# The sort of a two-layer graph network: order of its six tables, and squeezes of nine steps

## The chip, the cores and the metric

The kernel runs on one core of a Trainium2 chip. The metric is the device time of one launch in microseconds (us), as the median of several runs; lower is better. The core has five engines with queues of their own: TensorE (PE in the profile, with PEld for its weight loads), VectorE (DVE), ScalarE (ACT), GpSimd (POOL) and SyncE (SP, which here only issues transfers).

## The reference

There are 50000 nodes with 256 features and 75000 edges: 12500 random pairs in both directions and one loop edge `(i, i)` per node, all sorted by destination. Two residual blocks follow each other:

```python
_loop = jnp.arange(50000); src = concatenate([_s, _d, _loop]); dst = concatenate([_d, _s, _loop])
_o = jnp.argsort(dst, stable=True); src, dst = src[_o], dst[_o]

h = relu(layernorm(x));  x = x + attention(h)          # q[src].k[dst] per edge, softmax over the edges of a dst, v[src]
h = relu(layernorm(x));  x = x + three_layers(h)       # agg = segment_sum(h[src], dst) / deg; z = agg @ Wl + b + h @ Wr; ...
```

The loop edge is the last edge of its node. A node's number of links is the number of its other edges; most nodes have none or one, and the largest has six.

## The kernel before

The kernel first sorts the nodes by their number of links, so that later stages treat nodes without links ("lone") apart from linked ones and gather only as many neighbours as a node has. `program` (L3043) calls in order: `place_nodes` (the sort), `prepare` (weights, and the columns of indices read back from the sorted table), `attend` (attention of the linked nodes), `lone_chain` (everything of the lone nodes, and the places of the neighbours of the others), `link_layers` (three layers of the linked nodes). Each of these is a block: no engine starts the next one before all engines have finished it. After the sort each engine reads a flag; if the flag is 0, a general path for any graph is run in place of the regular one.

Only `place_nodes` is touched. Each of 128 partitions holds 586 edges in a row (`EC`). All of the arithmetic is VectorE's, as one chain: the helper `then` makes each instruction wait for the one before. Its parts, in the order of before:

- Up to L355 the loop edges are found, the links counted and one word written for each node. `squeeze(WE, 10)` (L356) packs the words of a partition together. `squeeze(width, bits)` runs `bits` steps; step b moves every word by 2^b positions if bit b of its distance is set, with four instructions over the whole width (L339 to L343). Ten steps cover a distance up to 1023, nine up to 511. `rest` clears what lies behind.
- L360 to L404 make five masks `has[k]` (0, 1, 2, 3, and 4 or more links), their running sums `inc[k]`, and the first place of each class in each partition (`start`, `lead`, `chunk`, `stop`, `last`), with two small matmuls for the sums over partitions.
- Class 0 (L475 to L480): `pack`, `squeeze(544, 10)`, `unpack`, `send`. Class 1 (L482 to L488) likewise, with `attach`.
- The nodes of two and more links are packed into `multi_w` (`squeeze(512, 9)`, L490 to L499), and then classes 2, 3 and 4 are cut from it (L516 to L522) with short squeezes of 128 or 136 columns.
- The table of places (which place each node has, L524 to L534) is number 5 (`K`), sent last. It reads `inc[k]` and `has[k]` of all classes.
- The checks (L537 to L554) fill columns of `bad`; their sum goes through a matmul of one column and becomes the flag (L556).

`send(k)` calls `merge(k)`, which writes the addresses `where_i[k]` and the data `put[k]` and raises `list_ready`. GpSimd waits for `list_ready` once per table, in the order of the tuple `ORDER`, and then issues that table's scatters (L226), each of 128 rows, one issue per chunk: 12 for class 0, 7 for class 1, 8 for class 2, 16 for class 3, 8 for class 4 and 16 for the table of places, 67 in all. At last it waits until all have landed. TensorE's one matmul per merged table (L249) follows `ORDER` too. VectorE must compute the tables in the order of `ORDER`, since both other engines count.

Of the kernel before, what the change touches and what calls it, by code (L numbers as in the profile page):

```python
# [8 lines left out]
ALU = mybir.AluOpType  # L9
# [3 lines left out]
P = 128  # L13
# [99 lines left out]
def place_nodes(nc, pl, con, src, dst, order, place_of):  # L113


    EC = pl.EC
    WN, GN = 512, 32
    NET = EC + GN + 512
    LISTS = ((0, 32, 12), (1, 32, 7), (2, 8, 8), (3, 1, 16), (4, 1, 8))
    K = len(LISTS)  # L120
    ROWG = ([g for _, g, _ in LISTS] + [GN])
    NB = 5 + 2 * K
    with ExitStack() as ctx:
        def sb(n, s, d=F32):
            return ctx.enter_context(nc.sbuf_tensor("srt_" + n, s, d))
# [6 lines left out]
        col, e1, part = sb("col", [P, 640]), sb("e1", [P, EC]), sb("part", [P, 1])  # L132
        loop, tmp, seen = sb("loop", [P, EC]), sb("tmp", [P, EC]), sb("seen", [P, EC + 1])
# [5 lines left out]
        field = sb("field", [P, WN], I32)  # L139
        deg, at, fl, word = sb("deg_n", [P, WN]), sb("at", [P, WN]), sb("fl", [P, WN]), sb("word", [P, EC])  # L140
        has = [sb(f"has{k}", [P, WN]) for k in range(K)]
        multi, inc = sb("multi", [P, WN]), [sb(f"inc{k}", [P, WN]) for k in range(K)]
        inc_m, place = sb("inc_m", [P, WN]), sb("place", [P, WN])
        count, base, total = sb("count", [P, K + 1]), sb("base", [P, K + 1]), sb("total", [P, K + 1])
        first, small = sb("first", [P, K + 1]), sb("small", [P, K + 1], I32)
        start, start_i = sb("start", [P, K + 1]), sb("start_i", [P, K + 1], I32)
# [24 lines left out]
        lists_out, sums_ready, sums_up = sem("lists_out"), sem("sums_ready"), sem("sums_up")  # L171
        block = ctx.enter_context(nc.Block())

        ORDER = (0, 1, 2, 3, 4, 5)
        MERGED = [k for k in ORDER if ROWG[k] > 1]

        @block.sync
# [77 lines left out]
        def _(dve):  # L255
            n = [0]

            def then(ins):

                n[0] += 1  # L260
                ins.then_inc(step, 1)
                dve.wait_ge(step, n[0])
# [72 lines left out]
            def squeeze(width, bits):  # L335

                for b in range(bits):
                    k = 1 << b
                    then(V.tensor_scalar(bit[:, 0:width], net[:, 0:width], 31 - b, 31,  # L339
                                         ALU.logical_shift_left, ALU.arith_shift_right))  # L340
                    then(V.tensor_tensor(hit[:, 0:width], bit[:, 0:width], net[:, 0:width], ALU.bitwise_and))
                    then(V.tensor_tensor(net[:, 0:width], net[:, 0:width], hit[:, 0:width], ALU.bitwise_xor))
                    then(V.tensor_tensor(net[:, 0:width], net[:, 0:width], hit[:, k:width + k], ALU.bitwise_or))  # L343

            def rest(width):

                then(V.memset(hit[:, width:NET], 0))
# [5 lines left out]
            then(V.scalar_tensor_tensor(out=word[:], in0=links[:], scalar=float(1 << 20), in1=word[:],  # L353
                                        op0=ALU.mult, op1=ALU.add))
            then(V.tensor_tensor(net[:, GN:WE], word[:], loop[:], ALU.mult))  # L355
            squeeze(WE, 10)  # L356
            V.tensor_copy(node_w[:], net[:, 0:WN])
            rest(WN)

# [46 lines left out]
            def pack(k, column, rank_in, mine, grow, w):  # L406

                V.tensor_scalar(tmp[:, 0:w], rank_in, lead[:, k:k + 1], None, ALU.add)
                then(V.tensor_scalar(word[:, 0:w], col[:, 0:w], 1.0, grow + 1.0, ALU.mult, ALU.add))
                then(V.tensor_tensor(word[:, 0:w], word[:, 0:w], tmp[:, 0:w], ALU.subtract))  # L410
                then(V.scalar_tensor_tensor(out=word[:, 0:w], in0=column, scalar=1024.0, in1=word[:, 0:w],
                                            op0=ALU.mult, op1=ALU.add))
                then(V.tensor_tensor(net[:, grow:grow + w], word[:, 0:w], mine, ALU.mult))

            def attach(high, mine, grow, w, at_bit):

                then(V.tensor_tensor(word[:, 0:w], high, mine, ALU.mult))
                then(V.tensor_copy(field[:, 0:w], word[:, 0:w]))
                then(V.tensor_scalar(field[:, 0:w], field[:, 0:w], at_bit, None, ALU.logical_shift_left))
                then(V.tensor_tensor(net[:, grow:grow + w], net[:, grow:grow + w], field[:, 0:w], ALU.bitwise_or))  # L420
# [49 lines left out]
            def send(k):  # L470
                if ROWG[k] > 1:
                    dve.sem_inc(head_ready, 1)
                merge(k)

            pack(0, col[:, 0:WN], inc[0][:], has[0][:], 32, WN)  # L475
            then(V.memset(net[:, 0:32], 0))
            squeeze(WN + 32, 10)
            rest(WN)
            unpack(0, 384, 0)
            send(0)  # L480

            pack(1, col[:, 0:WN], inc[1][:], has[1][:], 32, WN)  # L482
            then(V.memset(net[:, 0:32], 0))
            attach(fl[:], has[1][:], 32, WN, 19)
            squeeze(WN + 32, 10)
            rest(WN)
            unpack(1, 224, 19)
            send(1)  # L488

            then(V.tensor_scalar(word[:, 0:WN], col[:, 0:WN], 513.0, 1.0, ALU.mult, ALU.add))  # L490
            then(V.tensor_tensor(word[:, 0:WN], word[:, 0:WN], inc_m[:], ALU.subtract))
            then(V.tensor_tensor(net[:, 0:WN], word[:, 0:WN], multi[:], ALU.mult))
            then(V.scalar_tensor_tensor(out=fl[:], in0=deg[:], scalar=1024.0, in1=fl[:], op0=ALU.mult, op1=ALU.add))
            attach(fl[:], multi[:], 0, WN, 18)
            then(V.memset(net[:, WN:WN + 32], 0))
            squeeze(WN, 9)
            then(V.tensor_copy(multi_w[:], net[:, 0:P]))
# [2 lines left out]

            M = slice(0, P)
            then(V.tensor_scalar(field[:, M], multi_w[:], 18, None, ALU.logical_shift_right))
            then(V.tensor_copy(fl[:, M], field[:, M]))
            then(V.tensor_scalar(field[:, M], multi_w[:], 28, None, ALU.logical_shift_right))
            then(V.tensor_copy(deg[:, M], field[:, M]))
            then(V.tensor_scalar(field[:, M], multi_w[:], 14, 23, ALU.logical_shift_left, ALU.logical_shift_right))
            then(V.tensor_copy(at[:, M], field[:, M]))
            V.tensor_scalar(at[:, 128:256], deg[:, M], 2.0, None, ALU.is_equal)
            V.tensor_scalar(at[:, 256:384], deg[:, M], 3.0, None, ALU.is_equal)
            then(V.tensor_scalar(at[:, 384:512], deg[:, M], 3.5, None, ALU.is_gt))  # L510
            for j in range(3):
                mine = at[:, 128 + 128 * j:256 + 128 * j]
                ins = V.tensor_tensor_scan(valid[:, 128 + 128 * j:256 + 128 * j], zero[:, M], mine, 0.0, ALU.add, ALU.add)
            then(ins)
            for j, k in enumerate((2, 3, 4)):
                mine, grow = at[:, 128 + 128 * j:256 + 128 * j], 8 if k == 2 else 0  # L516
                then(V.memset(net[:, 0:P + 8], 0))
                pack(k, at[:, M], valid[:, 128 + 128 * j:256 + 128 * j], mine, grow, P)
                attach(fl[:, M], mine, grow, P, 19)
                squeeze(P + grow, 8 if k == 2 else 7)  # L520
                unpack(k, ROWG[k] * chunks[k], 19)
                send(k)  # L522

            for k in range(K):  # L524
                then(V.tensor_scalar(word[:, 0:1], start[:, k:k + 1], -1.0, None, ALU.add))
                if k == 0:
                    then(V.scalar_tensor_tensor(out=place[:], in0=inc[k][:], scalar=word[:, 0:1], in1=has[k][:],
                                                op0=ALU.add, op1=ALU.mult))
                else:
                    then(V.scalar_tensor_tensor(out=inc[k][:], in0=inc[k][:], scalar=word[:, 0:1], in1=has[k][:],  # L530
                                                op0=ALU.add, op1=ALU.mult))
                    then(V.tensor_tensor(place[:], place[:], inc[k][:], ALU.add))
            then(V.tensor_copy(item[K][:, :, 0], place[:]))
            send(K)  # L534
            V.tensor_copy(con["first_place"][:], place[:, 0:1])

            for k in range(K + 1):  # L537
                j = 2 + 2 * k
                g = ROWG[k]
                V.tensor_scalar(bad[:, j:j + 1], stop[:, k:k + 1], g * chunks[k] + 0.5, None, ALU.is_gt)  # L540
                if g > 1:
                    then(V.tensor_scalar(tail[:], lead[:, k:k + 1], 0.5, None, ALU.is_gt))
                    then(V.scalar_tensor_tensor(out=bad[:, j + 1:j + 2], in0=stop[:, k:k + 1], scalar=g - 0.5, in1=tail[:],
                                                op0=ALU.is_lt, op1=ALU.mult))
            V.tensor_scalar(bad[:, NB - 1:NB], inc_m[:, WN - 1:WN], P + 0.5, None, ALU.is_gt)
            limits = ((0, pl.linked[0]), (1, pl.linked[1]), (2, pl.linked[2]), (3, pl.linked[3]))
            for k, quads in limits:
# [4 lines left out]
            then(V.tensor_scalar(tail[:], total[:, K:K + 1], float(pl.N), None, ALU.not_equal))  # L552
            then(V.tensor_tensor(bad[:, 0:1], bad[:, 0:1], tail[:], ALU.add))
            V.tensor_reduce(got[:], bad[:], AX.X, ALU.add).then_inc(sums_ready, 1)  # L554
            dve.wait_ge(sums_up, 1)
            V.tensor_scalar(con["flag"][:], ps_row[0:1, 0:1], 0.5, None, ALU.is_lt)  # L556

# [2546 lines left out]
```

## Time and profile before

| | us |
|---|---|
| median of 3 runs | 3871.41 (3869.13 to 3876.02) |
| the profiled execution | 3872.78 |
| its span in the profile | 3871.2 |
| DVE busy | 2802.9 (72%) |
| PE busy | 3036.6 (78%) |
| POOL busy | 2281.0 (59%) |
| ACT busy | 1705.9 (44%) |

The span runs from the first to the last instruction of the profile; 1.58 us of the execution lie around it. Busy shares are means over all five stages. For one stage the timeline must be read: it lists the instructions of an engine with their start, their duration and what the engine waited for before them.

### The profile page before, as it was taken

Reading aid. Unit: us, or ns where it says so; the run is one execution under the profiler, and the core shown is the slowest. Engines: PE = TensorE matmul, PEld = TensorE weight load, DVE = VectorE, ACT = ScalarE, POOL = GpSimd, SP = SyncE. Lnnn points to the kernel's source line nnn. Section 1 sums busy time; section 2 is a strip of 40 time slices with the busy share of each in tenths; the row PEclk is TensorE's granted clock in tenths of the full one; section 3 lists DMA queues with packets and bytes.
Section 4 is the critical chain, followed back from the end, with each engine's and each line's share of the span. In section 5 each row is a group of like instructions: output and inputs, shape, how many; then the busy total and the mean of one; then the engine's idle time right before and its main releaser. Section 6 shows DMA issues by size and latency. Waiting matters only on the chain. (4 is left out here: it accounts for less than half of the span.)

```text
span 3871.2 us, 61949 instructions
## 1 busy us (share of the span) xinstructions
PE 3036.6 (78%) x21791; PEld 2846.5 (74%) x21791; DVE 2802.9 (72%) x6339; ACT 1705.9 (44%) x3458; POOL 2281.0 (59%) x2214
## 2 busy tenths in 40 slices
PE   0003789899999993999999999967998898647673
PEld 0002677788888883999999999967988897646663
DVE  8963888888888885888988898745655565445442
ACT  0003355567777763555555555433434343212221
POOL 0244775445555514577777777367737772777772
PEclk9997899999999996999999999988999898878886
DMA  0002122123222223344444444357656674555551
GB/s 11 4 3 42 34 78 76 65 72 104 93 99 96 92 73 113 132 158 160 163 153 154 161 160 160 122 169 191 229 175 200 199 228 152 172 146 176 169 181 62
DMA packets 187345, 486.72 MB, mean 126 GB/s; under 512 B 65321, under 2 KB 70494, under 8 KB 187018
## 3 DMA queue, kind: packets, MB, share of 16 engines
q0 software_dynamic: 97152, 217.09, 19.5%
q1 hardware_dynamic: 89866, 265.43, 19.2%
q8 instruction: 187, 3.06, 0.3%
q14 instruction: 140, 1.15, 0.1%
HBM read 258.54 MB, written 228.26 MB: 126 GB/s over the span
## 5 line engine op out<-in xcount | busy, mean ns | idle before, releaser
L1880 POOL DMA_INDIRECT link_rows<-h_rows,row_at x672 | 720.3, 1072 | 320.0 <-issue 217.4
L1968 ACT ACTIVATE link_mean<-link_sm,inv_deg 128x256 f32<-128x256 f32 x480 | 204.9, 497 | 717.9 <-DVE link_sm L2006 717.9
L1675 DVE TENSOR_TENSOR lone_hT_lo<-lone_h,lone_hT_hi 128x512 fp32r<-128x512 f32 x464 | 314.7, 679 | 108.6 <-ACT lone_hT_hi L1584 108.6
L1525 PE MATMUL lone_z<-w_hi_s,lone_hT_lo 128*128 128x256 f32 x1392 | 392.9, 282 | 0.0
L1523 PE MATMUL lone_z<-w_hi_s,lone_hT_hi 128*128 128x256 f32 x1392 | 392.7, 282 | 0.0
L1524 PE MATMUL lone_z<-w_lo_s,lone_hT_hi 128*128 128x256 f32 x1392 | 392.6, 282 | 0.0
L2011 DVE TENSOR_TENSOR link_hT_lo<-link_h,link_hT_hi 128x512 fp32r<-128x512 f32 x240 | 165.4, 689 | 310.1 <-ACT link_hT_hi L1977 310.1
L1584 ACT CAST lone_hT_hi<-lone_h 128x512 fp32r<-128x512 f32 x464 | 264.1, 581 | 221.2 <-PE lone_h L1502 221.1
L1923 PE MATMUL link_a<-ident,link_mean 128*128 128x128 f32 x960 | 158.7, 292 | 252.4 <-ACT link_mean L1968 252.4
L860 POOL DMA_INDIRECT att_xo<-in_x,node x160 | 166.6, 1041 | 309.6 <-DVE att_x L1228 271.3
L1450 POOL DMA_INDIRECT out_x<-lone_x,node x232 | 230.1, 992 | 195.1 <-DVE lone_x L1701 142.0
L1441 POOL DMA_INDIRECT lone_x<-in_x,node x232 | 235.5, 1015 | 170.5 <-issue 147.6
L1923 PEld LDWEIGHTS link_a<-ident,link_mean 128*128 128x128 f32 x960 | 118.5, 150 | 262.9 <-ACT link_mean L1968 262.9
L875 POOL DMA_INDIRECT src_at<-in_src,edge_at x224 | 230.9, 1031 | 108.5 <-issue 108.5
L1933 PE MATMUL link_z<-w_hi_r,link_hT_lo 128*128 128x256 f32 x960 | 281.4, 293 | 0.0
L1932 PE MATMUL link_z<-w_lo_r,link_hT_hi 128*128 128x256 f32 x960 | 281.3, 293 | 0.0
L1931 PE MATMUL link_z<-w_hi_r,link_hT_hi 128*128 128x256 f32 x960 | 280.5, 292 | 0.0
L1931 PE MATMUL link_z<-w_hi_l,link_aT_hi 128*128 128x256 f32 x960 | 275.0, 286 | 0.0
L1524 PEld LDWEIGHTS lone_z<-w_lo_s,lone_hT_hi 128*128 128x128 f32 x1392 | 263.8, 190 | 14.5
L1932 PE MATMUL link_z<-w_lo_l,link_aT_hi 128*128 128x256 f32 x960 | 274.5, 286 | 0.0
L1933 PE MATMUL link_z<-w_hi_l,link_aT_lo 128*128 128x256 f32 x960 | 273.8, 285 | 0.0
L2006 DVE TENSOR_TENSOR link_sm<-link_hs,link_rows 128x1024 f32<-128x1024 f32 x120 | 146.2, 1219 | 168.2 <-DMA link_rows<-h_rows,row_at 168.2
(388 smaller groups left out, 10917.8 us busy)
## 6 DMA issues: line engine op xcount, KB each, us to landing
h_rows<-lone_rows SPq DMA_DIRECT2D x174, 512.0 KB, 3.2
link_hs<-h_rows SPq DMA_DIRECT2D x120, 512.0 KB, 4.9
h_rows<-link_res SPq DMA_DIRECT2D x80, 512.0 KB, 3.4
x_rows<-att_x SPq DMA_DIRECT2D x40, 512.0 KB, 2.9
h_rows<-att_ho SPq DMA_DIRECT2D x40, 512.0 KB, 4.4
link_xs<-x_rows SPq DMA_DIRECT2D x40, 512.0 KB, 5.3
link_rows<-h_rows,row_at POOLq DMA_INDIRECT x672
lone_x<-in_x,node POOLq DMA_INDIRECT x232
```

The costliest lines, as they stand in the source:

```text
L875: G.indirect_dma_start(out=con["src_at"][:, at:at + 1], out_offset=None, in_=src_rows, in_offset=bass.IndirectOffsetOnAxis(ap=con["edge_at ...
L1441: G.indirect_dma_start(out=xs[q % XR][:, t, :], out_offset=None, in_=x[:, :], in_offset=bass.IndirectOffsetOnAxis(ap=con["node"][:, at:at ...
L1523: nc.tensor.matmul(region, hT_hi[s.u][j][:, mine], hi[:, c, :], start=False, stop=False)
L1524: nc.tensor.matmul(region, hT_hi[s.u][j][:, mine], lo[:, c, :], start=False, stop=False)
L1525: ins = nc.tensor.matmul(region, hT_lo[s.u][j][:, mine], hi[:, c, :], start=False, stop=(t == 1 and c == C - 1))
L1584: nc.scalar.copy(hT_hi[s.u][j][:], ps_h[j][:, :]).then_inc(hi_ready, 1)
L1675: V.tensor_tensor(hT_lo[s.u][j][:], ps_h[j][:, :], hT_hi[s.u][j][:].bitcast(F32), ALU.subtract).then_inc(lo_ready, 1)
L1880: G.indirect_dma_start(out=rows[s % RS][:, t, :], out_offset=None, in_=h_rows[q.k][:, :], in_offset=bass.IndirectOffsetOnAxis(ap=con["row_ ...
L1923: ins = nc.tensor.transpose(ps_a[j][:, at:at + P], mean[q.n2][:, 2 * j + t, c * P:(c + 1) * P], con["ident"][:])
L1931: nc.tensor.matmul(region, v_hi[:, mine], hi[:, c, :], start=False, stop=False)
L1932: nc.tensor.matmul(region, v_hi[:, mine], lo[:, c, :], start=False, stop=False)
L1933: ins = nc.tensor.matmul(region, v_lo[:, mine], hi[:, c, :], start=False, stop=(end and c == C - 1))
```

## The change

- `ORDER` becomes `(5, 2, 3, 4, 0, 1)`: the table of places first, then the three short classes, then classes 0 and 1. VectorE's code is moved to match.
- The checks are computed behind class 4, ahead of classes 0 and 1. The read of their sum (the flag) stays at the end.
- The three squeezes of ten steps have nine (`BITS`), and three columns of `bad` are added that raise the flag's sum if a distance could pass 511.
- So that the moved parts don't overwrite what classes 0 and 1 still need, there are three new tiles (`multi_fl`, `multi_deg`, `multi_at`), and the table of places uses `tmp` in place of writing over `inc[k]`.

```diff
-    WN, GN = 512, 32
+    WN, GN, BITS = 512, 32, 9
...
-    NB = 5 + 2 * K
+    NB = 8 + 2 * K
...
+        multi_fl, multi_deg, multi_at = sb("multi_fl", [P, WN]), sb("multi_deg", [P, P]), sb("multi_at", [P, WN])
...
-        ORDER = (0, 1, 2, 3, 4, 5)
+        ORDER = (5, 2, 3, 4, 0, 1)
...
-            squeeze(WE, 10)
+            squeeze(WE, BITS)
...
-            pack(0, col[:, 0:WN], inc[0][:], has[0][:], 32, WN)
-            then(V.memset(net[:, 0:32], 0))
-            squeeze(WN + 32, 10)
-            rest(WN)
-            unpack(0, 384, 0)
-            send(0)
-
-            pack(1, col[:, 0:WN], inc[1][:], has[1][:], 32, WN)
-            then(V.memset(net[:, 0:32], 0))
-            attach(fl[:], has[1][:], 32, WN, 19)
-            squeeze(WN + 32, 10)
-            rest(WN)
-            unpack(1, 224, 19)
-            send(1)
...
             for k in range(K):
                 then(V.tensor_scalar(word[:, 0:1], start[:, k:k + 1], -1.0, None, ALU.add))
                 if k == 0:
                     then(V.scalar_tensor_tensor(out=place[:], in0=inc[k][:], scalar=word[:, 0:1], in1=has[k][:],
                                                 op0=ALU.add, op1=ALU.mult))
                 else:
-                    then(V.scalar_tensor_tensor(out=inc[k][:], in0=inc[k][:], scalar=word[:, 0:1], in1=has[k][:],
+                    then(V.scalar_tensor_tensor(out=tmp[:, 0:WN], in0=inc[k][:], scalar=word[:, 0:1], in1=has[k][:],
                                                 op0=ALU.add, op1=ALU.mult))
-                    then(V.tensor_tensor(place[:], place[:], inc[k][:], ALU.add))
+                    then(V.tensor_tensor(place[:], place[:], tmp[:, 0:WN], ALU.add))
             then(V.tensor_copy(item[K][:, :, 0], place[:]))
             send(K)
             V.tensor_copy(con["first_place"][:], place[:, 0:1])
+
+            then(V.tensor_scalar(word[:, 0:WN], col[:, 0:WN], 513.0, 1.0, ALU.mult, ALU.add))
...
+            squeeze(WN, 9)
...
+            for j, k in enumerate((2, 3, 4)):
...
+                squeeze(P + grow, 8 if k == 2 else 7)
+                unpack(k, ROWG[k] * chunks[k], 19)
+                send(k)
...
+            V.tensor_scalar(bad[:, NB - 2:NB - 1], stop[:, K:K + 1], EC + GN - (1 << BITS) + 0.5, None, ALU.is_lt)
+            for j, k in ((3, 0), (4, 1)):
+                then(V.tensor_tensor(tail[:], stop[:, K:K + 1], stop[:, k:k + 1], ALU.subtract))
+                then(V.tensor_scalar(bad[:, NB - j:NB - j + 1], tail[:], (1 << BITS) - 32.5, None, ALU.is_gt))
...
             V.tensor_reduce(got[:], bad[:], AX.X, ALU.add).then_inc(sums_ready, 1)
+
+            pack(0, col[:, 0:WN], inc[0][:], has[0][:], 32, WN)
+            then(V.memset(net[:, 0:32], 0))
+            squeeze(WN + 32, BITS)
+            rest(WN)
+            unpack(0, 384, 0)
+            send(0)
+
+            pack(1, col[:, 0:WN], inc[1][:], has[1][:], 32, WN)
+            then(V.memset(net[:, 0:32], 0))
+            attach(fl[:], has[1][:], 32, WN, 19)
+            squeeze(WN + 32, BITS)
+            rest(WN)
+            unpack(1, 224, 19)
+            send(1)
+
             dve.wait_ge(sums_up, 1)
             V.tensor_scalar(con["flag"][:], ps_row[0:1, 0:1], 0.5, None, ALU.is_lt)
```

## Rows read from the trace of the kernel before

**Rows 1.** Windows by stage: busy of each engine, granted clock, DMA share, GB/s.
```profile
0.00:295.45 295.45, 5.31 (x19) 4.10 (x19) 235.21 (x610) 0.00 (x0) 71.33 (x82) 1.00 0.02 6
326.89:1495.20 1168.31, 1027.20 (x5942) 886.40 (x5943) 965.45 (x2486) 710.22 (x1406) 638.80 (x627) 0.94 0.25 80
1495.20:2500.00 1004.80, 970.91 (x7786) 949.56 (x7785) 873.45 (x2216) 533.84 (x1059) 662.67 (x662) 0.98 0.44 151
2500.00:3871.00 1371.00, 1023.97 (x8020) 1000.95 (x8018) 713.58 (x986) 450.35 (x967) 908.21 (x844) 0.87 0.56 174
```

**Rows 2.** Timeline of POOL, the sort: start us, duration us, instruction, idle before.
```profile
127.81 1.14 POOL L226 DMA_INDIRECT node_order<-srt_put,srt_where_i  x1 [123.90 <-DVEq L444]
...
167.70 1.32 POOL L226 DMA_INDIRECT node_order<-srt_put,srt_where_i  x1 [23.78 <-DVEq L444]
...
175.95 0.97 POOL L226 DMA_INDIRECT node_order<-srt_put,srt_where_i  x1 [0.30 <-issue]
...
235.22 1.00 POOL L226 DMA_INDIRECT node_order<-srt_put,srt_where_i  x1 [5.28 <-DVE srt_put L434]
...
267.44 0.97 POOL L226 DMA_INDIRECT node_places<-srt_put_p,srt_where_i  x1 [0.30 <-issue]
...
286.60 0.97 POOL L226 DMA_INDIRECT node_places<-srt_put_p,srt_where_i  x1 [0.30 <-issue]
```

**Rows 3.** Timeline of DVE: end of the sort, first instruction of the next block.
```profile
262.00 0.15 DVE L535 CAST first_place<-srt_place 128x1 int32<-128x1 f32 x1
262.07 0.14 DVE L540 TENSOR_SCALAR srt_bad<-srt_stop 128x1 f32<-128x1 f32 x1
...
266.39 0.17 DVE L554 TENSOR_REDUCE srt_got<-srt_bad 128x1 f32<-128x15 f32 x1
266.84 0.15 DVE L556 TENSOR_SCALAR flag<-srt_ps_row 1x1 int32<-1x1 f32 x1 [0.28 <-PE srt_ps_row L252]
295.73 0.24 DVE L671 MEMSET src_at<- 128x224 int32 x1 [28.75 <-issue]
```

**Rows 4.** Timeline of ACT, next block's start, and ACT's reads of the flag.
```profile
295.45 1.28 ACT L645 ACT_TABLE_LOAD   x1 [295.45 <-PEq L123]
...
L85 ACTq TENSOR_LOAD <-flag x14: 275/278/478, 294.6 to 3865.2; - x14
```

**Rows 5.** The issues of L226, 262 to 290 us: duration min/median/max, landing.
```profile
L226 POOL DMA_INDIRECT node_places<-srt_put_p,srt_where_i x16: 971/972/975, 267.4 to 286.6; - x16
...
DMA to landing us min/median/max: 2.1/2.1/2.1
```

**Rows 6.** Timeline of DVE: a step of each squeeze begins, and what follows it.
```profile
65.29 0.48 DVE L339 TENSOR_SCALAR srt_bit<-srt_net 128x618 int32<-128x618 int32 x1
...
68.32 0.43 DVE L357 COPY srt_node_w<-srt_net 128x512 int32<-128x512 int32 x1
...
132.77 0.48 DVE L339 TENSOR_SCALAR srt_bit<-srt_net 128x544 int32<-128x544 int32 x1
...
135.60 0.44 DVE L339 TENSOR_SCALAR srt_bit<-srt_net 128x544 int32<-128x544 int32 x1
...
154.89 0.44 DVE L339 TENSOR_SCALAR srt_bit<-srt_net 128x544 int32<-128x544 int32 x1
...
157.65 0.44 DVE L339 TENSOR_SCALAR srt_bit<-srt_net 128x544 int32<-128x544 int32 x1
```

**Rows 7.** Timeline of DVE: the first instruction of each part of the sort.
```profile
89.53 0.49 DVE L408 TENSOR_SCALAR srt_tmp<-srt_inc,srt_lead 128x512 f32<-128x512 f32 x1
...
126.94 0.49 DVE L408 TENSOR_SCALAR srt_tmp<-srt_inc,srt_lead 128x512 f32<-128x512 f32 x1
...
167.02 0.43 DVE L490 TENSOR_SCALAR srt_word<-srt_col 128x512 f32<-128x512 f32 x1
...
219.37 0.17 DVE L517 MEMSET srt_net<- 128x136 int32 x1 [0.21 <-DVE srt_put L439]
...
234.42 0.17 DVE L517 MEMSET srt_net<- 128x136 int32 x1
...
249.62 0.14 DVE L525 TENSOR_SCALAR srt_word<-srt_start 128x1 f32<-128x1 f32 x1
```

**Rows 8.** Timeline of DVE: small instructions of the checks, each waiting for the last.
```profile
264.64 0.16 DVE L549 TENSOR_TENSOR srt_bad<-srt_bad,srt_tail 128x1 f32<-128x1 f32 x1
264.83 0.15 DVE L548 TENSOR_SCALAR srt_tail<-srt_first 128x1 f32<-128x1 f32 x1
265.02 0.16 DVE L549 TENSOR_TENSOR srt_bad<-srt_bad,srt_tail 128x1 f32<-128x1 f32 x1
```

**Rows 9.** The issues of L226, 219 to 262 us, beside busy DVE.
```profile
L226 POOL DMA_INDIRECT node_order<-srt_put,srt_where_i x28: 971/972/1397, 220.0 to 261.1; - x28
...
DMA to landing us min/median/max: 2.1/2.1/3.4
```

More of the change, by code:

```diff
@@ L473, in send @@
                 merge(k)
-            pack(0, col[:, 0:WN], inc[0][:], has[0][:], 32, WN)
-            then(V.memset(net[:, 0:32], 0))
-            squeeze(WN + 32, 10)
-            rest(WN)
-            unpack(0, 384, 0)
-            send(0)
-            pack(1, col[:, 0:WN], inc[1][:], has[1][:], 32, WN)
-            then(V.memset(net[:, 0:32], 0))
-            attach(fl[:], has[1][:], 32, WN, 19)
-            squeeze(WN + 32, 10)
-            rest(WN)
-            unpack(1, 224, 19)
-            send(1)
+            for k in range(K):
+                then(V.tensor_scalar(word[:, 0:1], start[:, k:k + 1], -1.0, None, ALU.add))
+                if k == 0:
+                    then(V.scalar_tensor_tensor(out=place[:], in0=inc[k][:], scalar=word[:, 0:1], in1=has[k][:],
+                                                op0=ALU.add, op1=ALU.mult))
+                else:
+                    then(V.scalar_tensor_tensor(out=tmp[:, 0:WN], in0=inc[k][:], scalar=word[:, 0:1], in1=has[k][:],
+                                                op0=ALU.add, op1=ALU.mult))
+                    then(V.tensor_tensor(place[:], place[:], tmp[:, 0:WN], ALU.add))
+            then(V.tensor_copy(item[K][:, :, 0], place[:]))
+            send(K)
+            V.tensor_copy(con["first_place"][:], place[:, 0:1])
             then(V.tensor_scalar(word[:, 0:WN], col[:, 0:WN], 513.0, 1.0, ALU.mult, ALU.add))
@@ L492, in _ @@
             then(V.tensor_tensor(net[:, 0:WN], word[:, 0:WN], multi[:], ALU.mult))
-            then(V.scalar_tensor_tensor(out=fl[:], in0=deg[:], scalar=1024.0, in1=fl[:], op0=ALU.mult, op1=ALU.add))
-            attach(fl[:], multi[:], 0, WN, 18)
+            then(V.scalar_tensor_tensor(out=multi_fl[:], in0=deg[:], scalar=1024.0, in1=fl[:], op0=ALU.mult, op1=ALU.add))
+            attach(multi_fl[:], multi[:], 0, WN, 18)
             then(V.memset(net[:, WN:WN + 32], 0))
@@ L502, in _ @@
             then(V.tensor_scalar(field[:, M], multi_w[:], 18, None, ALU.logical_shift_right))
-            then(V.tensor_copy(fl[:, M], field[:, M]))
+            then(V.tensor_copy(multi_fl[:, M], field[:, M]))
             then(V.tensor_scalar(field[:, M], multi_w[:], 28, None, ALU.logical_shift_right))
-            then(V.tensor_copy(deg[:, M], field[:, M]))
+            then(V.tensor_copy(multi_deg[:, M], field[:, M]))
             then(V.tensor_scalar(field[:, M], multi_w[:], 14, 23, ALU.logical_shift_left, ALU.logical_shift_right))
[L507 to L510, printed above, removed]
+            then(V.tensor_copy(multi_at[:, M], field[:, M]))
+            V.tensor_scalar(multi_at[:, 128:256], multi_deg[:, M], 2.0, None, ALU.is_equal)
+            V.tensor_scalar(multi_at[:, 256:384], multi_deg[:, M], 3.0, None, ALU.is_equal)
+            then(V.tensor_scalar(multi_at[:, 384:512], multi_deg[:, M], 3.5, None, ALU.is_gt))
             for j in range(3):
-                mine = at[:, 128 + 128 * j:256 + 128 * j]
+                mine = multi_at[:, 128 + 128 * j:256 + 128 * j]
                 ins = V.tensor_tensor_scan(valid[:, 128 + 128 * j:256 + 128 * j], zero[:, M], mine, 0.0, ALU.add, ALU.add)
@@ L515, in _ @@
             for j, k in enumerate((2, 3, 4)):
-                mine, grow = at[:, 128 + 128 * j:256 + 128 * j], 8 if k == 2 else 0
+                mine, grow = multi_at[:, 128 + 128 * j:256 + 128 * j], 8 if k == 2 else 0
                 then(V.memset(net[:, 0:P + 8], 0))
-                pack(k, at[:, M], valid[:, 128 + 128 * j:256 + 128 * j], mine, grow, P)
-                attach(fl[:, M], mine, grow, P, 19)
+                pack(k, multi_at[:, M], valid[:, 128 + 128 * j:256 + 128 * j], mine, grow, P)
+                attach(multi_fl[:, M], mine, grow, P, 19)
                 squeeze(P + grow, 8 if k == 2 else 7)
@@ L522, in _ @@
                 send(k)
[L524 to L529, printed above, removed]
-                    then(V.scalar_tensor_tensor(out=inc[k][:], in0=inc[k][:], scalar=word[:, 0:1], in1=has[k][:],
-                                                op0=ALU.add, op1=ALU.mult))
-                    then(V.tensor_tensor(place[:], place[:], inc[k][:], ALU.add))
-            then(V.tensor_copy(item[K][:, :, 0], place[:]))
-            send(K)
-            V.tensor_copy(con["first_place"][:], place[:, 0:1])
             for k in range(K + 1):
```

## The prediction

> **What bounds the kernel now.** I read the windows by stage first [rows 1]. The change touches only the sort, which fills the first 295.45 of 3871.2 us. There DVE is busy for 235.21 us, POOL for 71.33, PE for 5.31, and the DMA engines for 2% of the time. No later block can overlap with it, because every engine waits at the block's end; ACT's first instruction of the next block stands at 295.45 with an idle time of 295.45 before it [rows 4]. So a microsecond taken from the end of the sort is a microsecond off the kernel, if the later stages then run as they do now.
>
> The question is which engine ends the sort. In POOL's timeline [rows 2] the first issue of class 0 comes after 123.90 us of idling, and that of class 1 after 23.78 us more, both behind DVE (DVEq L444 is the signal that a table is ready). POOL is a follower that long. From 235.22 on it idles only by the 0.30 us that lie between any two issues: 16 issues of class 3, 8 of class 4 and 16 of the places stand in one queue, one each 1.28 us ((286.60 - 267.44)/15), to 286.60 + 0.97 = 287.57. DVE's timeline [rows 3] ends at 266.84 + 0.15 = 266.99 and then has 28.75 us of nothing. So two things stand one behind the other: DVE's chain until the short classes are ready, and then a queue of 40 issues on POOL which outlasts DVE by 20.58 us. The order of the tables is what puts the 40 cheap-to-compute issues at the end. Behind the last issue come 295.45 - 287.57 = 7.88 us to the next block: the last scatter lands 2.1 us after its issue [rows 5], at about 288.7, and the flag is read at 294.6 [rows 4].
>
> **The change, part by part.** I lay the measured parts of DVE's chain in the new order. Their lengths are differences of the starts in [rows 7], with the ends from [rows 3].
>
> Nine steps in place of ten. A step of the first squeeze is 68.32 - 65.29 = 3.03 us, one of 544 columns is 157.65 - 154.89 = 2.76 us [rows 6]. All three are in the chain, none beside other work: 3.03 + 2 x 2.76 = 8.55 us less. Nothing in a step depends on how many words move.
>
> The places move to the front. They need only `inc`, `has` and `start`, which stand at 89.53; that becomes 89.53 - 3.03 = 86.50. They take 262.00 - 249.62 = 12.38 us, so the table is ready at 98.88, and DVE goes on at 98.95 after the first place is copied (0.07 to the next start).
> The nodes of several links with class 2 take 219.37 - 167.02 = 52.35: ready at 151.30. Class 3 takes 234.42 - 219.37 = 15.05: 166.35. Class 4 takes 249.62 - 234.42 = 15.20: 181.55. The new tiles have the shapes of the old ones, so they cost nothing on DVE; the writes to `tmp` replace writes to `inc` one for one.
> The checks take 266.39 + 0.17 - 262.07 = 4.49 us. Added are one instruction that waits for nothing (0.07 to its successor, as between the first two of [rows 3]) and two pairs of waiting ones at 0.19 each [rows 8], 0.07 + 4 x 0.19 = 0.83. They end at 186.87. They are no shorter for being moved; what they leave is the way between the last list and the end, where in the kernel before they lay beside POOL's queue and cost nothing. Now all 5.32 us are ahead of the two large classes and on the path. PE's one-column matmul of the sums is far from both neighbours in its queue, and the flag at the end no longer waits for it.
> Class 0 takes 126.94 - 89.53 = 37.41, less 2.76: 34.65, ready at 221.52. Class 1 takes 167.02 - 126.94 = 40.08, less 2.76: 37.32, ready at 258.84.
>
> Then POOL. A table's first issue follows DVE's going on by 167.70 - 167.02 = 0.68 us [rows 2, 7] (0.87 for class 0). It issues the places from 99.6 to about 120, class 2 from 152.0 to 162.2, class 3 from 167.1 and class 4 behind it to 197.8, class 0 from 222.3 to about 238.4. Each queue is empty before the next large table is ready, class 0's by 20 us. So behind DVE only class 1 is left: seven issues from 259.52, 175.95 + 0.97 - 167.70 = 9.22 us long, to 268.74. That is the new end in place of 287.57: 18.83 us earlier. With the same 7.88 behind it the next block starts at 276.62.
>
> Where it goes: the 20.58 us that POOL outlasted DVE become 9.90 (0.68 + 9.22), and DVE's end moves from 266.56 (the checks' last) by -8.55 + 0.83 to 258.84. Roughly, 11 us come from the order and 8 from the three steps. What is late next is DVE's own chain.
>
> What the trace doesn't show, with bounds. DVE and POOL beside each other: before, 51 issues started while DVE had work left (all but the places), after it are 60. An issue beside the first 544-wide step of class 1 goes with 135.60 - 132.77 = 2.83 us in place of 2.76 [rows 6], so 0.07 for about two issues. Nine more cost 0.3 us, and the places' own five long instructions lose their neighbours, which gives about as much back: I take 0, bounds -0.3 and +0.9. POOL's last seven: at the fastest pitch 7 x 1.28 less the gap of 0.30 are 8.7, and if all were as slow as the slowest of [rows 9] (1.397 and a gap of 0.30) 11.9; DVE stands still by then, as it did for the 16 of [rows 5] which all took 0.97. I keep 9.22, bounds -0.5 and +2.7. The last landing took 2.1 for the places and up to 3.4 for others [rows 9]; the class 1 scatters carry 256 bytes a row in place of 128. I take 2.1, bounds 0 and +1.3.
>
> The Trainium skill speaks against overlapping the two. Its page SBUF — State Buffer, section "SBUF: two separate sides", holds that DVE's two-port instructions and GpSimd have one port pair under an exclusive lock, and that a DMA issued by GpSimd can wait for its descriptors five times as long (about 3100 ns against 620) beside a DVE copy. Here the longest of 28 issues beside a busy DVE took 1.397 us against a median of 0.972 [rows 9], so the trace bears out a small delay and not a fivefold one. Even by that rule the last seven issues keep their length, since DVE is done.
>
> Sum, against the profiled execution: 3872.78 - 18.83 = 3853.95. The median of the three runs stands 1.37 below that execution, so the same sum gives 3871.41 - 18.83 = 3852.58, which I forecast as 3852.6.
>
> **The rivals.**
> A. Slower: POOL's issues hold DVE. Some 28 issues get new neighbours (the 16 of the places beside the 512-wide squeeze, class 4's 8 and the last of class 3 beside the checks and class 0). If each stopped DVE for its whole 0.97 us, DVE's chain would be 27 us longer: 3852.6 + 27 = 3879.8. It takes the whole gain from 18.83/28 = 0.67 us an issue on, and is slower by over 0.2% only from 0.95 on. Against it: the 12 issues beside class 1's pack show 0.07 for two of them, and class 3's and class 4's parts agree within 0.15 us with very different neighbours [rows 7]. The skill's lock is this rule in its other direction. 2 in 100.
> B. It doesn't do what it says: a new check fires, or nine steps don't reach, and the general path runs. No row prices that path; it would begin after the sort's 277 us and be more work than the 3545 us of the regular one, so well above 3871. Counted from the reference's inputs (not from the trace), `stop` of all nodes is at least 382 in each partition where the check wants over 106.5, and its difference to the `stop` of classes 0 and 1 is at most 189 and 312 where it wants under 479.5. The distances then stay under 512. 1 in 100.
> C. The 28.75 us before DVE's next block [rows 3] are not POOL's doing but a fixed time behind DVE's end. Then the block starts at 258.99 + 28.46 = 287.45 and the gain is 8.0: 3863.4, within 0.2%. For it speaks only that 5.9 us between the last landing and the flag's read have no instruction in them; against it that POOL's wait for all scatters is written out and ends 7.88 before. 2 in 100.
> D. The later stages give it back. In the last one the granted clock is 0.87 and PE is busy for 1023.97 us [rows 1]; a clock 0.01 lower there would cost 12 us: 3864.4, no difference. Nothing there refers to the time since the start, and the tables hold the same numbers, so only chance speaks for it; the three runs lie within 6.9 us. 3 in 100.
>
> **How the numbers follow.** The forecast has 92 in 100. Its bounds add to -0.8 and +4.9 around 3852.6, and the runs before reach 2.3 below and 4.6 above their median; both at once are unlikely, so I take 3847 to 3860. That leaves out C and D (5 in 100), A and B (3) and the ends of the forecast's own case. What a measurement can tell from no change is 0.2%, 7.7 us, that is from 3863.7 on. Faster: the forecast, 0.92. Within 0.2%: C and D, 0.05. Slower: A and B, 0.03.
>
> **What would show it.** In the changed kernel's timeline of POOL the issues come in the order 16, 8, 16 and 8, 12, 7, with idle stretches near 32, 5, 24 and 21 us between the groups, and the last group ends near 268.7. DVE's squeezes of 618 and 544 columns have nine rows of each line. DVE's last list stands near 258.8, the next block's first instruction near 276.6, and every later stage keeps its length to within a few us: from the next block's start to the end it is 3871.2 - 295.45 = 3575.75 us before, and should be after. I am wrong on the sum if the last POOL issue is not class 1's or comes over 0.9 us behind DVE's list, on the tail if the gap of 7.88 us changes, on the chain if a part's length in the new order differs from its old one by over 0.5 us, and on rigidity if the stretch behind the sort is not 3575.75 within 4 us.

## The result and the profile after

The changed kernel takes 3849.65 us (median of five runs, 3847.81 to 3853.49) against 3871.41: ratio 0.9943 (95% interval 0.9928 to 0.9957). On a second chip, in the same rounds as two further kernels, it took 3851.25 against 3870.93: ratio 0.9949 (0.9937 to 0.9961). I had forecast 3852.6, and 18.8 us less than before; the two chips give 21.8 and 19.7 us less.

| us | before | after |
|---|---|---|
| profiled execution | 3872.78 | 3852.29 |
| span | 3871.2 | 3850.7 |
| last scatter's issue ends | 287.57 | 268.12 |
| next block's first instruction | 295.45 | 276.01 |
| from there to the span's end | 3575.75 | 3574.69 |

Windows by stage of the changed kernel (busy time of PE, PEld, DVE, ACT, POOL with counts, granted clock, DMA share, GB/s); the first answers to the first of [rows 1], with DVE busy for 227.77 us in place of 235.21:

```profile
0.00:276.01 276.01, 5.23 (x19) 4.09 (x19) 227.77 (x603) 0.00 (x1) 71.07 (x82) 1.00 0.02 6
276.01:1474.40 1198.39, 1034.68 (x5970) 890.66 (x5971) 980.69 (x2528) 721.82 (x1433) 641.27 (x625) 0.93 0.25 79
1474.40:3850.00 2375.60, 2000.61 (x15804) 1956.15 (x15802) 1587.09 (x3201) 984.10 (x2026) 1572.53 (x1508) 0.92 0.51 164
```

The timeline of POOL in the changed kernel answers to [rows 2] (start us, duration us, instruction, idle before):

```profile
99.72 1.35 POOL L227 DMA_INDIRECT node_places<-srt_put_p,srt_where_i  x1 [95.81 <-DVEq L445]
...
152.16 0.97 POOL L227 DMA_INDIRECT node_order<-srt_put,srt_where_i  x1 [31.43 <-DVEq L445]
...
167.20 1.00 POOL L227 DMA_INDIRECT node_order<-srt_put,srt_where_i  x1 [5.06 <-DVE srt_put L435]
...
222.19 0.99 POOL L227 DMA_INDIRECT node_order<-srt_put,srt_where_i  x1 [23.82 <-DVEq L445]
...
259.48 0.97 POOL L227 DMA_INDIRECT node_order<-srt_put,srt_where_i  x1 [21.03 <-DVEq L445]
...
267.15 0.97 POOL L227 DMA_INDIRECT node_order<-srt_put,srt_where_i  x1 [0.30 <-issue]
```

Read the idle times in the brackets. POOL now waits for DVE in front of every group but for the eight issues of class 4, which stand behind class 3's; the long queue of 40 is gone, and seven issues are left behind DVE's last table. The timelines of DVE and ACT at the end of the sort answer to [rows 3, 4]:

```profile
257.22 1.43 DVE L440 SCALAR_TENSOR_TENSOR srt_put<-srt_ps_next,srt_here,srt_item 128x64 int32<-128x64 f32 x7
258.80 0.15 DVE L562 TENSOR_SCALAR flag<-srt_ps_row 1x1 int32<-1x1 f32 x1
276.30 0.24 DVE L677 MEMSET src_at<- 128x224 int32 x1 [17.35 <-issue]
...
276.01 1.28 ACT L651 ACT_TABLE_LOAD   x1 [276.01 <-PEq L123]
```

DVE's rest before the next block has shrunk from 28.75 to 17.35 us.

### The profile page after: what moved, and what is told of

Same layout as the page of the kernel before. It is cut to its first block and busy times, and to the rows that moved or that the text cites. A ratio compares the mean times of both kernels' runs of the same rounds, so it can differ in the third digit from the quotient of the medians.

```text
span 3850.7 us, 61942 instructions
## 1 busy us (share of the span) xinstructions
PE 3040.5 (79%) x21791; PEld 2850.9 (74%) x21791; DVE 2795.5 (73%) x6332; ACT 1705.9 (44%) x3458; POOL 2284.9 (59%) x2214
## 3 DMA queue, kind: packets, MB, share of 16 engines
q14 instruction: 140, 1.15, 0.1%
## 5 line engine op out<-in xcount | busy, mean ns | idle before, releaser
L1937 PE MATMUL link_z<-w_hi_l,link_aT_hi 128*128 128x256 f32 x960 | 277.3, 289 | 0.0
L894 POOL DMA_INDIRECT att_xl<-in_x,src_at x224 | 227.0, 1014 | 68.3 <-issue 68.3
```

The lines of the kernel that those rows point to most:

```text
L1937: nc.tensor.matmul(region, v_hi[:, mine], hi[:, c, :], start=False, stop=False)
```

## The experiments

A run's total scatters by some microseconds, so the sharper measures are two marks in the trace that move together: when ACT first reads the flag, right after every engine has left the sort, and ACT's first instruction of the next block, 0.8 to 0.9 us later. The flag's read stands at 294.6 before [rows 4] and 275.2 after:

```profile
L85 ACTq TENSOR_LOAD <-flag x14: 276/278/477, 275.2 to 3844.9; - x14
```

All medians are of runs of the kernel with its own runs of the kernel before beside it.

### The three steps alone

```diff
 (the kernel before)
-            squeeze(WE, 10)
+            squeeze(WE, 9)
...
-            squeeze(WN + 32, 10)
+            squeeze(WN + 32, 9)
...
-            squeeze(WN + 32, 10)
+            squeeze(WN + 32, 9)
```

> The kernel before with nine steps in place of ten in its three long squeezes, nothing else (no new checks, old order). My theory (DVE's chain releases POOL's long queue, so a step taken out moves everything behind it): the next block starts 3.03 + 2 x 2.76 = 8.55 us earlier, at 286.9 in place of 295.45, and the median is 3871.4 - 8.55 = 3862.9. Rival (the steps lie beside POOL's queue of 40 issues, which ends the sort, and so cost nothing): the next block at 295.4, median 3871.4.

Measured: the next block starts at 286.57, 8.88 us earlier, against 8.55 expected; ratio 0.9983 (0.9974 to 0.9992), so 6.6 us of the total (3.1 to 10.1, which holds the 8.88). ACT's first instruction and the last issue of the unchanged queue in this kernel:

```profile
286.57 1.28 ACT L645 ACT_TABLE_LOAD   x1 [286.57 <-PEq L123]
...
277.72 0.97 POOL L226 DMA_INDIRECT node_places<-srt_put_p,srt_where_i  x1 [0.30 <-issue]
```

The last issue moved by 286.60 - 277.72 = 8.88 us. So the rival falls: although POOL's queue ended the sort, it started when DVE let it, and every step removed lies before that point.

### The order alone

```diff
 (the changed kernel)
-            squeeze(WE, BITS)
+            squeeze(WE, 10)
...
-            squeeze(WN + 32, BITS)
+            squeeze(WN + 32, 10)
...
-            squeeze(WN + 32, BITS)
+            squeeze(WN + 32, 10)
```

> The changed kernel with ten steps again, its new order and its checks kept. My theory (the two parts add): the next block starts at 276.0 + 8.55 = 284.6, median 3849.65 + 8.55 = 3858.2; so the order alone is worth 10.9 us. Rival (the order does it all, the steps are hidden): 276.0 and 3849.7.

Measured: the next block at 284.64, median 3858.35, ratio to before 0.9968 (0.9956 to 0.998).

```profile
284.64 1.28 ACT L651 ACT_TABLE_LOAD   x1 [284.64 <-PEq L123]
```

The order with its added checks is worth 295.45 - 284.64 = 10.8 us and the steps 284.64 - 276.01 = 8.6. The two single parts add up: 8.9 + 10.8 = 19.7, together 19.4. The rival, by which the order does it all, would have left the block at 276.0.

### The checks behind class 1

```diff
 (the changed kernel; the block of checks is moved, its text is the same)
             V.tensor_copy(con["first_place"][:], place[:, 0:1])
...
-            for k in range(K + 1):          # L524 to L544, down to
-                j = 2 + 2 * k
...
-            V.tensor_reduce(got[:], bad[:], AX.X, ALU.add).then_inc(sums_ready, 1)
             pack(0, ...)
...
             send(1)
+            for k in range(K + 1):
+                j = 2 + 2 * k
...
+            V.tensor_reduce(got[:], bad[:], AX.X, ALU.add).then_inc(sums_ready, 1)
             dve.wait_ge(sums_up, 1)
```

> The changed kernel with its checks put behind class 1, so that DVE computes them while POOL issues the last seven scatters. My theory (the sort ends 9 us behind DVE's last list, and what DVE does beside that is free): the block of 181.60 to 186.73 leaves the path, the next block starts at 276.0 - 5.1 = 270.9, median 3844.5. Rival 1 (DVE and POOL hold each other up at the shared port): the seven issues take up to 1.4 us in place of 0.97, the next block at up to 273.9, median 3847.5. Rival 2 (DVE's own end sets the block's end): no gain, 276.0 and 3849.7.

Measured: the next block at 271.14, 4.87 us earlier than in the changed kernel (5.1 expected). Its first median was 3847.16, its second 3846.97 (ratio to before 0.9938, 0.9926 to 0.995); in those second rounds the changed kernel stood at 3851.25. DVE's timeline and POOL's at the end of the sort:

```profile
252.37 1.43 DVE L440 SCALAR_TENSOR_TENSOR srt_put<-srt_ps_next,srt_here,srt_item 128x64 int32<-128x64 f32 x7 [0.27 <-DVE srt_where_i L432]
259.07 0.17 DVE L559 TENSOR_REDUCE srt_got<-srt_bad 128x1 f32<-128x18 f32 x1
259.52 0.15 DVE L562 TENSOR_SCALAR flag<-srt_ps_row 1x1 int32<-1x1 f32 x1 [0.28 <-PE srt_ps_row L253]
...
254.64 0.97 POOL L227 DMA_INDIRECT node_order<-srt_put,srt_where_i  x1 [21.25 <-DVEq L445]
...
262.29 0.97 POOL L227 DMA_INDIRECT node_order<-srt_put,srt_where_i  x1 [0.30 <-issue]
```

DVE writes the flag at 259.52, later than in the changed kernel (258.80), and yet the block ends almost 5 us sooner: rival 2 falls. The seven issues take 0.97 us beside the checks; rival 1 falls too. So the part of the change that put the checks ahead of the two large classes, taken by itself, costs 4.9 us.

### Class 0 last

```diff
 (the changed kernel)
-        ORDER = (5, 2, 3, 4, 0, 1)
+        ORDER = (5, 2, 3, 4, 1, 0)
...
-            pack(0, ...)  ...  send(0)      # and class 1 behind it
+            pack(1, ...)  ...  send(1)      # and class 0 behind it
```

> The changed kernel with classes 0 and 1 swapped, so that the last table has 12 issues in place of seven. DVE does the same work. My theory (behind DVE's last list only the last table's issues count, at 1.28 us each): 5 x 1.28 = 6.4 us later, the next block at 282.4, median 3856.0. Rival (the block's end stands at a fixed time behind DVE's end): 276.0 and 3849.7.

Measured: the next block at 282.33, 6.3 us later; median 3855.7, ratio to before 0.9966 (0.9952 to 0.998). DVE writes the flag at the same time as in the changed kernel:

```profile
258.76 0.15 DVE L562 TENSOR_SCALAR flag<-srt_ps_row 1x1 int32<-1x1 f32 x1
...
259.44 0.97 POOL L227 DMA_INDIRECT node_order<-srt_put,srt_where_i  x1 [25.31 <-DVEq L445]
...
273.48 0.97 POOL L227 DMA_INDIRECT node_order<-srt_put,srt_where_i  x1 [0.30 <-issue]
```

Twelve issues from 259.44 to 274.45 in place of seven from 259.48 to 268.12. With DVE's end the same, the block's end moved by what the last table's queue grew.

### The places issued twice

```diff
 (the changed kernel; behind the loop that issues a table's scatters)
+                if k == K:               # spare: a new tensor in DRAM for the second copy
+                    rows = spare.rearrange("(n g) w -> n (g w)", g=g)
+                    for c in range(chunks[k]):
+                        G.indirect_dma_start(out=rows, ...the same...).then_inc(lists_out, 16)
-            pool.wait_ge(lists_out, 16 * sum(chunks))
+            pool.wait_ge(lists_out, 16 * (sum(chunks) + chunks[K]))
```

> The changed kernel with the 16 scatters of the places issued a second time, into a spare table, right behind the first: 32 issues in a row beside DVE's long squeeze of the nodes with several links, ended long before class 2 is ready. It prices one issue beside a busy DVE. My theory (0.03 us of DVE's time an issue, from the 0.26 us by which this part became longer with nine more issues beside it): class 2's list 16 x 0.03 = 0.5 us later, the next block at 276.5, median 3850.2. Rival A (an issue holds DVE for its whole 0.97 us): 15.5 us later, the next block at 291.5, median 3865.2.

Measured: the next block at 278.12, later by 2.1 us and not 0.5; median 3859.16, ratio to before 0.9964 (0.9951 to 0.9977). The extra issues run from 121.42 to 141.97. DVE's timeline of the part beside them, from the end of the places to the start of class 3:

```profile
99.25 0.15 DVE L495 CAST first_place<-srt_place 128x1 int32<-128x1 f32 x1
...
104.48 0.43 DVE L348 TENSOR_SCALAR srt_bit<-srt_net 128x512 int32<-128x512 int32 x1
107.12 0.43 DVE L348 TENSOR_SCALAR srt_bit<-srt_net 128x512 int32<-128x512 int32 x1
...
128.23 0.23 DVE L504 COPY srt_multi_w<-srt_net 128x128 int32<-128x128 int32 x1
...
131.23 0.41 DVE L513 TENSOR_SCALAR srt_field<-srt_multi_w 128x128 int32<-128x128 int32 x1
...
133.83 0.53 DVE L417 TENSOR_SCALAR srt_tmp<-srt_valid,srt_lead 128x128 f32<-128x128 f32 x1
...
152.40 0.17 DVE L524 MEMSET srt_net<- 128x136 int32 x1 [0.21 <-DVE srt_put L448]
```

and the same ends in the changed kernel, with the copy behind the long squeeze:

```profile
98.85 0.15 DVE L487 CAST first_place<-srt_place 128x1 int32<-128x1 f32 x1
...
127.84 0.23 DVE L496 COPY srt_multi_w<-srt_net 128x128 int32<-128x128 int32 x1
...
151.53 0.17 DVE L516 MEMSET srt_net<- 128x136 int32 x1 [0.21 <-DVE srt_put L440]
```

The part takes 53.15 us in place of 52.68: 0.47 us for 16 issues, and rival A (0.97 each) falls. That is the expected 0.03 us an issue on the mean, but by luck: the 0.26 us from which I had taken this price turned out to be no price of issues (see the chain, part by part, below), and the mean hides where the 0.47 comes from. Up to the copy behind the long squeeze both kernels take 28.98 and 28.99 us, so the six extra issues beside it cost nothing: a 512-wide step beside issues takes 107.12 - 104.48 = 2.64 us, the same as one without neighbours. All of the 0.47 comes from the ten issues beside the short instructions behind it, nearly 0.05 each. Two of the lines above show it: 0.41 us where the changed kernel has 0.23, and 0.53 where it has 0.29.

The other 1.6 us are not DVE's work beside the issues. 0.40 stood there before the first of them, from DVE's wait for the loaded edges on (18.63 us against 19.02), and 1.28 came in the stretch between POOL's last issue (268.94) and the flag's read (277.3), which is 8.4 us here and 7.0 to 7.1 in the ten other traces. The last seven scatters land 2.1 to 2.2 us after their issue here too, so the growth lies behind the landing. Why it grew in this kernel, none of the runs tells; its number of scatters, 83, is the highest. The median is 15.2 us under its kernel before, where the changed kernel's is 19.7 to 21.8 under; 2.1 us of this is the sort's, and the rest lies within what the stretch behind the flag's read scatters by, which is the longest of all in this trace (below).

### Eight steps where they reach, and the checks last

```diff
 (the kernel with the checks last)
-            squeeze(WE, BITS)
+            squeeze(WE, 8)
...
-            squeeze(WN + 32, BITS)          # class 0 only
+            squeeze(WN + 32, 8)
...
-            ... EC + GN - (1 << BITS) + 0.5, None, ALU.is_lt)
-            for j, k in ((3, 0), (4, 1)):
+            ... EC + GN - (1 << 8) + 0.5, None, ALU.is_lt)
+            for j, k, bits in ((3, 0, 8), (4, 1, BITS)):
...
-                then(V.tensor_scalar(bad[...], tail[:], (1 << BITS) - 32.5, None, ALU.is_gt))
+                then(V.tensor_scalar(bad[...], tail[:], (1 << bits) - 32.5, None, ALU.is_gt))
```

> The kernel with the checks last, and eight steps in place of nine in the first squeeze and in class 0's, with the checks' bounds changed to match; class 1's keeps nine. My theory: 3.03 + 2.76 = 5.8 us less than with the checks last, the next block at 265.1, median 3838.7. Rival 1 (a check for the eight steps fires and the general path runs): well over 4000. Rival 2 (DVE's checks beside the last issues become the end): DVE has 5.3 us of them and POOL 8.6, so no change of this sum unless the checks grow by over 3 us.

Measured: the next block at 265.17, as expected, but a median of 3848.82 against 3874.40 for the kernel before on that chip (ratio 0.9935, 0.9921 to 0.9948), 25.6 us less where the sort alone had shrunk by 30.3.

```profile
265.17 1.28 ACT L651 ACT_TABLE_LOAD   x1 [265.17 <-PEq L123]
```

Its 3848.82 can't be set beside the changed kernel's 3849.65, which came from another chip. So the three went to one chip together.

### The three on one chip

> The changed kernel as it is, on one chip with the two better versions, since their medians came from different chips. My theory (the sort's microseconds reach the total one for one, and what differs besides is the later stages' own scatter of some us): the flag is read at 275.2 as before, and the median is 19 to 21 us under the kernel before. Rival (part of the gain comes from the later stages' clock): on another chip the gain is over 23 or under 16 us.

> The kernel with the checks last again. My theory: the flag is read at 270.3, and the median is 4.9 us under that of the changed kernel on the same chip, give or take the 3 us of a median's scatter. Rival (the later stages give it back): the two medians agree within 1 us.

> The kernel with the checks last and eight steps in two squeezes again. My theory: the flag is read at 264.4, and the median is 10.8 us under that of the changed kernel on the same chip, give or take 3 us. Rival (the later stages give a part back, as its first median suggests, which lay 25.6 under the kernel before where 30 were expected): 5 to 6 us under the changed kernel, with a stretch behind the flag's read that is 5 us longer in the trace.

| | flag read | median | under before (3870.93) | ratio (95%) |
|---|---|---|---|---|
| changed kernel | 275.1 | 3851.25 | 19.7 | 0.9949 (0.9937 to 0.9961) |
| checks last | 270.2 | 3846.97 | 24.0 | 0.9938 (0.9926 to 0.995) |
| checks last, eight steps | 263.9 | 3840.85 | 30.1 | 0.9919 (0.9907 to 0.9932) |

The sort's gains against the kernel before (19.5, 24.4 and 30.7 by the flag's read) come out in the totals (19.7, 24.0, 30.1). So the later stages give nothing back that grows with the sort's gain. They scatter: from the flag's read to the span's end the eleven traces have between 3572.4 (the steps alone) and 3580.3 us (the places twice), with no order in them; the kernel before has 3576.6, the eight steps 3579.9 in their first trace and 3575.6 in their second. So the first trace of the eight steps is 3.3 us longer there than the kernel before, which goes most of the way to its first, smaller gain (4.7 us less than the sort's), and the second run didn't repeat it. The last kernel beats both: its median is 10.4 us under the changed one's.

## Why the prediction was right

**What bounds.** The step that carried everything was to read POOL's 40 issues as a queue behind DVE and not as the bound of the sort. It held: the steps alone gave 8.9 us with that queue untouched, and class 0 in the last place cost 6.3 us with DVE untouched.

**The chain, part by part.** Forecast and measured starts of DVE's parts in the changed kernel:

| part starts | forecast | measured |
|---|---|---|
| places | 86.50 | 86.45 |
| nodes of several links | 98.95 | 98.92 |
| class 3 | 151.30 | 151.53 |
| class 4 | 166.35 | 166.40 |
| checks | 181.55 | 181.60 |
| class 0 | 186.87 | 186.73 |
| class 1 | 221.52 | 221.51 |
| flag (class 1 ready) | 258.84 | 258.80 |

The largest single miss is the part of the nodes of several links, the one with nine more issues beside it: 52.61 in place of 52.35, so 0.26 us. I had named 0.3 for these nine, and that the two agree is luck. Up to the copy of `multi_w` the part takes 28.92 us in both kernels, the nine issues included. The 0.26 is one pause in front of an instruction of class 2, at a time when POOL issues nothing (its queue is idle from 120.73 to 152.16). Before, and after:

```profile
195.94 0.23 DVE L497 COPY srt_multi_w<-srt_net 128x128 int32<-128x128 int32 x1
...
216.69 0.23 DVE L425 TENSOR_SCALAR srt_here<-srt_col,srt_last 128x8 f32<-128x8 f32 x1
216.83 0.23 DVE L426 TENSOR_SCALAR srt_skip<-srt_col,srt_stop 128x8 f32<-128x8 f32 x1
```

```profile
148.59 0.23 DVE L426 TENSOR_SCALAR srt_here<-srt_col,srt_last 128x8 f32<-128x8 f32 x1
148.98 0.23 DVE L427 TENSOR_SCALAR srt_skip<-srt_col,srt_stop 128x8 f32<-128x8 f32 x1 [0.16 <-issue]
```

The second instruction starts 0.39 us behind the first in place of 0.14. All six traces with the new order and nine steps have this pause; those with ten or eight steps, and the old order, don't. What makes it, no run shows. The 0.26 was given back in class 3 (0.18 shorter than forecast) and in the checks (0.19 shorter), class 4 came out as forecast and class 0 was 0.13 longer. I had taken 0 because the places' long instructions would lose their neighbours and give the 0.3 back; they gave nothing back (12.47 us in place of 12.45). That the whole chain came out 0.04 us short of the forecast is in part such cancelling, and luck. That a part keeps its length to 0.3 us wherever it is put is what made the sum close; nearly every instruction of this chain waits for nothing but its forerunner.

**POOL's tail** was the term that was mis-sized: 9.22 us forecast, 8.64 measured (259.48 to 268.12). I had taken the old class 1 group whole, and beside a busy DVE its first issue took 1.32 us [rows 2], its second 1.15 and its sixth 1.04. Now DVE rests, and all seven take 0.97. I had the row for that, the 16 at 971 to 975 ns [rows 5], and had even written that DVE stands still by then; I should have taken its length, which was my lower bound. (My upper bound, 11.9, counts one gap too many: seven issues of 1.397 and six gaps of 0.30 are 11.6.) This is 0.58 of the 0.61 us by which the sort ended earlier than forecast. The gap behind the last issue stayed at 7.9 us to ACT's first instruction, and the last seven scatters land 2.1 to 2.2 us after their issue, so 256 bytes a row land no later here than 128.

**Behind the sort** I assumed 3575.75 us and the profiled execution had 3574.69, 1.06 less. I also let the median stand 1.37 under the profiled execution, as before, and it stands 2.64 under. That scatter, not the sort, makes 2.3 of the 3.0 us between the median (21.8 less) and the forecast (18.8 less); on the second chip it was 19.7.

**The split.** I had written about 11 us for the order and 8 for the steps. Measured are 10.8 and 8.6, and 8.9 for the steps in the old order.

**The checks.** I had put their 5.3 us on the path and not asked what that means: that they'd be free in the 8.6 us of POOL's tail. The kernel with the checks last shows 4.9 us of it. The move forward made the flag's read at the end wait for nothing, but nobody waited for the flag before the last scatter had landed.

**The rivals.** A (issues hold DVE): nothing beside the long squeeze and nearly 0.05 us an issue beside short instructions, where it would have taken 0.67 to eat the gain. The Trainium skill's page SBUF — State Buffer, section "SBUF: two separate sides", has the one that comes second blocked for the whole instruction of the first. Here a 512-wide squeeze step is not longer by anything that can be seen beside the issues of the places, so the traces bear out only small delays of single issues and of single instructions. B: the flag sent the regular path, with the later stages' lengths unchanged. C (a fixed time behind DVE's end): with class 0 last and with the checks last the block's end and DVE's end moved apart from each other; it follows POOL's last issue. D (given back later): in the eleven traces the stretch behind the sort shows no trend over gains from 9 to 31 us; a few microseconds that change from run to run remain.

## What to carry to other kernels

Where one engine computes tables and another sends them, the end lies at the last table's computing plus its own queue: put the table with the shortest queue last (here seven issues in place of twelve were worth 6.3 us) and those with long queues as early as their data allow. Work that only the end needs, such as checks, belongs into the shadow of that last queue, not ahead of it. A chain in which each instruction waits for the one before can be rearranged on paper to about 0.3 us a part, if the lengths are taken as differences of starts; what a queue costs must be taken from rows in which the neighbours are those that it will have.

## What the runs showed of the hardware

GpSimd's scatter issues slow VectorE's chain little: 16 more of them cost 0.47 us, all of it in 128- and 136-wide instructions (a 136-wide step's first instruction took 0.31 in place of 0.23, a 128-wide one 0.53 in place of 0.29), while the 512-wide squeeze step beside the issues of the places stays at 2.64 us. Long instructions aren't always spared: beside class 0's issues the first 544-wide step takes 2.83 us in place of 2.76, before [rows 6] and after, and a 512-wide shift ahead of it 0.60 in place of 0.43. The other way round, an issue beside busy VectorE takes up to 1.35 us in the changed kernel (1.40 before [rows 9]) where it takes 0.97 alone. Such an issue and the gap behind it take 1.28 us alone, whether the table has 256 bytes a row (class 1) or 128 (the places). Between POOL's last issue and the first read after the block lie 7.0 to 7.1 us in ten traces whether the places (128 bytes a row) or a large class (256 bytes) was sent last, and 8.4 in the one with 83 scatters, which stays unexplained.
